# Wide query/key and feed-forward products, a moved weight split and a reordered stretch in a layer kernel

## What was changed

The first query/key sums of chunks 0 and 1 are made in one product of 256 columns each instead of two of 128 ("QT" goes), and wait for both tiles; a small product ("KEEP") stands ahead of them. Two splits of weights go from GpSimd to VectorE, and one small addition goes from ScalarE to GpSimd. In "D2" the products high x high and high x low become one of 512 columns into the two halves of a bank, which VectorE adds in two steps. "ST" 6 to 8 stand together, ahead of "TANH" 4 and 5, and "GATE" 4 moves behind "PV" 0 to 2. The branch of "F2" for tiles outside BY_ROWS is met by no tile.

```diff
-    order = [("XT0", 0), ("XT0", 1)] + [("QT", i, t) for t in range(2) for i in (0, 1)]
-    order += [("QA", i, 1, 0) for i in (0, 1)] + [("QA", i, 0, 0) for i in (2, 3)]
+    order = [("XT0", 0), ("XT0", 1), ("KEEP", 7)]
+    order += [("QA", i, a, 0) for a in (0, 1) for i in (0, 1)] + [("QA", i, 0, 0) for i in (2, 3)]
     order += [("QA", i, 0, 1) for i in (0, 1)]
...
-    order += [("ST", 5)] + d2(0, 3) + [("F2", u, 3) for u in PAIRED]
-    order += [("ST", 6), ("TANH", 4), ("GATE", 4), ("ST", 7), ("TANH", 5), ("ST", 8)]
-    order += bias(0, 1) + pv(0, 1, 2)
+    order += [("ST", 5)] + d2(0, 3) + [("F2", u, 3) for u in PAIRED] + st(2)
+    order += [("TANH", 4), ("TANH", 5)] + bias(0, 1) + pv(0, 1, 2) + [("GATE", 4)]
...
         def sums_in_psum(u):
-            return [bank[:, k, 0:E] for k in home[("F2", u, 0)]]
+            if u in BY_ROWS:
+                return [bank[:, k, 0:E] for k in home[("F2", u, 0)]]
+            return bank_of("F2", u, 0)[:, 0:E], bank_of("F2", u, 0)[:, E:2 * E]
...
             def rsqrt(b):
-                if b == 1:
-                    pool.wait_ge(veps_act, 1)
-                else:
-                    pool.wait_ge(mv_done, 2 * b + 2)
-                    nc.gpsimd.tensor_scalar(veps[:, 2 * b:2 * b + 2], mv[:, 2 * b:2 * b + 2, 1], EPS, None,
-                                            ALU.add).then_inc(veps_pool, 1)
-                    pool.wait_ge(veps_pool, b - 1)
+                pool.wait_ge(mv_done, 2 * b + 2)
+                nc.gpsimd.tensor_scalar(veps[:, 2 * b:2 * b + 2], mv[:, 2 * b:2 * b + 2, 1], EPS, None,
+                                        ALU.add).then_inc(veps_pool, 1)
+                pool.wait_ge(veps_pool, b)
...
-            pool.wait_ge(xn_done, 2)
-            for q in range(2):
-                pool.wait_ge(wqk_hi, q + 1)
-                nc.gpsimd.tensor_tensor(quarter(wql, 0, q), as_loaded(0, q), quarter(wqh, 0, q).bitcast(f32),
-                                        ALU.subtract).then_inc(wqk_lo, 1)
             rsqrt(1)
...
-            act.wait_ge(mv_done, 4)
-            nc.scalar.activation(veps[:, 2:4], mv[:, 2:4, 1], ACT.Copy, bias=EPS).then_inc(veps_act, 1)
             high_wqk(1)
...
             apply_tile(1, 2)
+            low_wqk(0)
             norm_stats(1)
             norm_mean(1)
+            low_wqk(1)
             low_first(0)
...
-                    if u in PAIRED:
-                        nc.vector.scalar_tensor_tensor(yh[:, u % 2, :], spot("F2", u), 0.5, b2s[:],
-                                                       ALU.mult, ALU.add).then_inc(yh_done, 1)
-                        continue
                     one, other = sums_in_psum(u)
                     nc.vector.scalar_tensor_tensor(yh[:, u % 2, :], other, 0.5, b2s[:],
                                                    ALU.mult, ALU.add).then_inc(yh_side, 1)
-                    dve.wait_ge(yh_side, u - BY_ROWS[0] + 1)
+                    dve.wait_ge(yh_side, u - EARLY + 1)
                     nc.vector.scalar_tensor_tensor(yh[:, u % 2, :], one, 0.5, yh[:, u % 2, :],
                                                    ALU.mult, ALU.add).then_inc(yh_done, 1)
...
-                    return cols.stop // P if cols.stop <= SQ else KC * (cols.stop // SQ - 1) + kc + 1
+                    return 2 if cols.stop <= SQ else KC * (cols.stop // SQ - 1) + kc + 1
...
-                elif s[0] == "QT":
-                    pe.wait_ge(wqk_hi, s[1] + 1)
-                    project(("QK", 0, s[1]), s[2] * P, P, passes=((0, 0),), first=s[2] == 0, last=False)
...
-                    todo = [(fc, a, b) for fc in (2 * part, 2 * part + 1) for a, b in ((0, 0), (0, 1), (1, 0))]
-                    for n, (fc, a, b) in enumerate(todo):
+                    todo = [(fc, low) for fc in (2 * part, 2 * part + 1)
+                            for low in ((False, True) if fc < FC - 1 else (True, False))]
+                    for n, (fc, low) in enumerate(todo):
                         for half in range(2):
                             u = PAIRED[(half + turn) % 2]
                             rows, c = slice(64 * half, 64 * half + 64), (u % 4) * P
-                            m = nc.tensor.matmul(spot("F2", u), (hTh, hTl)[a][rows, fc, c:c + P], w2s[rows, fc, b, :],
-                                                 start=(turn, part, n) == (0, 0, 0),
-                                                 stop=(turn, part) == (0, 3) and n == len(todo) - 1)
+                            if low:
+                                m = nc.tensor.matmul(bank_of("F2", u, 0)[:, 0:E], hTl[rows, fc, c:c + P],
+                                                     w2s[rows, fc, 0, :], start=False, stop=False)
+                            else:
+                                m = nc.tensor.matmul(bank_of("F2", u, 0), hTh[rows, fc, c:c + P],
+                                                     w2s[rows, fc].rearrange("p a e -> p (a e)"),
+                                                     start=(turn, part, n) == (0, 0, 0),
+                                                     stop=(turn, part) == (0, 3) and n == len(todo) - 1)
```

More of the change, by code:

```diff
@@ L263, in layer_kernel @@
             sem(n) for n in ("stats_done", "mv_done", "veps_done", "rstd_done", "xn_done"))
-        veps_pool, veps_act = sem("veps_pool"), sem("veps_act")
+        veps_pool = sem("veps_pool")
         xt_made, xt_hi, xt_lo = sem("xt_made"), sem("xt_hi"), sem("xt_lo")
@@ L322, in place @@
                         upper = kind == "F2" and late and s[1] in BY_ROWS and k == home[s][1]
-                        taken[k].append((s[:2], (yh_side, s[1] - BY_ROWS[0] + 1) if upper else (done, value)))
+                        taken[k].append((s[:2], (yh_side if upper else done, value)))
             for n, s in enumerate(order):
@@ L1002, in _ @@
                     end = (1, 0) if s[1] >= 2 else (0, 1)
-                    project(("QK", 0, s[1]), 0, SQ, passes=(s[2:],), first=s[2:] == (0, 0) and s[1] >= 2,
-                            last=s[2:] == end)
+                    project(("QK", 0, s[1]), 0, SQ, passes=(s[2:],), first=s[2:] == (0, 0), last=s[2:] == end)
                 elif s[0] == "QK":
@@ L1136, in _ @@
                     wait_free(s)
[L1137 to L1141, removed]
+                    if u in BY_ROWS:
+                        for n, (fc, a, b) in enumerate([(fc, a, b) for fc in fs for a, b in ((0, 0), (0, 1), (1, 0))]):
+                            for half, dst in enumerate(sums_in_psum(u)):
+                                rows = slice(64 * half, 64 * half + 64)
+                                m = nc.tensor.matmul(dst, (hTh, hTl)[a][rows, fc, c:c + P], w2s[rows, fc, b, :],
+                                                     start=part == 0 and n == 0, stop=part == 3 and n == 5)
+                        if part == 3:
+                            m.then_inc(f2_made, 1)
+                        continue
+                    for fc in fs:
+                        for low in ((False, True) if fc < FC - 1 else (True, False)):
+                            if low:
+                                m = nc.tensor.matmul(bank_of("F2", u, 0)[:, 0:E], hTl[:, fc, c:c + P], w2s[:, fc, 0, :],
+                                                     start=False, stop=False)
+                            else:
+                                m = nc.tensor.matmul(bank_of("F2", u, 0), hTh[:, fc, c:c + P],
+                                                     w2s[:, fc].rearrange("p a e -> p (a e)"),
+                                                     start=fc == 0, stop=fc == FC - 1)
                     if part == 3:
```

## The program it belongs to

```python
x = L0_attn_query                       # 4 x 256 x 256, f32
xn = _layernorm(x, axis=-1)
# attention over 16 heads of 16: mixed = xn @ Wqkv.T; softmax(q k^T / 4) v; @ Wproj.T + bproj
s = _L0_attn_ref(xn, ..., Wqkv, Wproj, bproj)
# feed-forward: gelu(xn @ proj1.T + b1) @ proj2.T + b2, 1024 hidden units
g = _silu(_L0_ffn_ref(xn, proj1, b1, proj2, b2, ...))
return x + s * g
```

## Baseline

| what | value |
|---|---|
| median of 3 runs | 115.35 us (115.22 to 117.14) |
| the profiled execution's own time | 117.14 us |
| its span | 115.3 us |
| TensorE (PE) busy | 110.5 us, 96% |
| VectorE (DVE) busy | 82.5 us, 72% |
| ScalarE (ACT) busy | 76.4 us, 66% |
| GpSimd (POOL) busy | 71.8 us, 62% |
| chain that ended last, on PE | 93% |
| granted TensorE clock | 1.0 over the span |

### Its profile

One profiled execution on the slowest core, in us unless ns is written; L12 is line 12 of the kernel. 1 busy time (PEld: TensorE's weight loads), 2 busy tenths in 40 slices (PEclk: granted clock), 3 DMA queues, 4 the chain that ended last, 5 costly groups with the idle time before them and its releaser, 6 DMA issues.

```text
span 115.3 us, 3226 instructions
## 1 busy us (share of the span) xinstructions
PE 110.5 (96%) x1240; PEld 91.6 (79%) x1240; DVE 82.5 (72%) x153; ACT 76.4 (66%) x114; POOL 71.8 (62%) x95
## 2 busy tenths in 40 slices
PE   5999999999999999999999999999999999999980
PEld 5489999869888998899888889994976958576660
DVE  0784887443978989895797899014949678999761
ACT  5253696473787850097887986989978798799000
POOL 4371649509889960079777766999999202467480
PEclk9999999999999999999999999999999999999999
DMA  3999956465523564664000000900000000020214
GB/s 89 318 387 387 311 168 201 145 210 200 202 58 83 175 210 139 196 203 134 9 8 9 0 0 26 343 0 1 13 8 6 6 0 6 0 91 6 91 48 137
DMA packets 9779, 13.32 MB, mean 116 GB/s; under 512 B 2468, under 2 KB 5156, under 8 KB 9636
## 3 DMA queue, kind: packets, MB, share of 16 engines
q1 hardware_dynamic: 9204, 12.82, 33.9%
q10 hardware_dynamic: 560, 0.30, 0.9%
HBM read 5.51 MB, written 1.05 MB: 57 GB/s over the span
## 4 chain that ended last, share of the span: by engine, by line
PE 93%; DMA 2%; DVE 2%; POOL 1%; issue 0%; POOLq 0%
PE bank L1077 33%; PE bank L946 19%; PE bank L1156 13%; PE bank L1104 8%; PE bank L1090 7%; PE bank L1123 5%; PE bank L1140 5%; DMA xs<-x 2%; PE bank L1167 2%; PE bank L991 1%; PE bank L982 1%; POOL rstd L497 1%; DVE bank L915 0%; DVE stats L732 0%; DVE fin L926 0%
## 5 line engine op out<-in xcount | busy, mean ns | idle before, releaser
L831 DVE TENSOR_REDUCE negm<-bank 128x4 f32<-128x1024 f32 x32 | 37.9, 1220 | 7.8 <-PE bank L1090 7.7
L557 POOL TENSOR_TENSOR hTl<-hG,hTh 128x512 fp32r<-128x512 f32 x16 | 20.3, 1294 | 5.4 <-ACT hTh L682 5.2
L695 ACT ACTIVATE PT<-bank 128x1024 f32<-128x1024 f32 x16 | 15.7, 1027 | 2.5 <-PE bank L1104 2.5
L676 ACT ACTIVATE hG<-bank,b1s 128x512 f32<-128x512 f32 x16 | 10.7, 682 | 6.8 <-PE bank L1077 6.8
L1090 PEld LDWEIGHTS bank<-ks,qs 48*128 48x128 f32 x128 | 11.7, 186 | 2.0
L1090 PE MATMUL bank<-ks,qs 48*128 48x256 f32 x128 | 12.9, 279 | 0.0
L1077 PE MATMUL bank<-w2s,hTh 64*128 64x512 f32 x64 | 11.9, 398 | 0.0
L1104 PE MATMUL bank<-qs,ks 50*128 50x256 f32 x128 | 11.1, 292 | 0.0
L1077 PE MATMUL bank<-xTh,w1l 64*128 64x512 f32 x64 | 11.1, 392 | 0.0
L1077 PE MATMUL bank<-xTh,w1h 64*128 64x512 f32 x64 | 10.9, 416 | 0.0
L1104 PEld LDWEIGHTS bank<-qs,ks 50*128 50x128 f32 x128 | 8.9, 186 | 2.4 <-issue 0.8
(11 more groups left out here) (118 smaller groups left out, 271.0 us busy)
## 6 DMA issues: line engine op xcount, KB each, us to landing
qs<-stage SPq DMA_DIRECT2D x24, 128.0 KB, 3.0
ks<-stage SPq DMA_DIRECT2D x24, 128.0 KB, 2.9
w_raw<-w SPq DMA_DIRECT2D x1, 1024.0 KB, 8.3
w_in_place<-w SPq DMA_DIRECT2D x1, 1024.0 KB, 11.5
xb<-x SPq DMA_DIRECT2D x1, 1024.0 KB, 5.1
wqkv_raw<-wqkv SPq DMA_DIRECT2D x3, 256.0 KB, 3.5
xs<-x SPq DMA_DIRECT2D x3, 256.0 KB, 5.8
out<-fin SPq DMA_DIRECT2D x6, 128.0 KB, 1.9
```

The lines of the kernel that those rows point to most:

```text
L557: nc.gpsimd.tensor_tensor(hTl[:, n % FC, :], hG[:, n % FC, :], hTh[:, n % FC, :].bitcast(f32), ALU.subtract).then_inc(h_lo, 1)
L676: nc.scalar.activation(hG[:, f, :], bank_of(*s), ACT.Gelu, bias=b1s[:, f:f + 1]).then_inc(gelu_done, 1)
L695: nc.scalar.activation(exp_of(w), scores_of(*s), ACT.Exp).then_inc(exp_done, 1)
L831: nc.vector.tensor_reduce(negm[:, j, :, s[1] % 2, b, :], scores_of(*s), axis=AX.X, op=ALU.max, negate=True).then_inc(max_done, 1)
```

## Timing with the edit

The edit cost 0.57% of the run time.

| | kernel before | kernel after |
|---|---|---|
| median, 11 runs each, taken together | 115.74 us | 116.27 us |
| ratio, with its 95% interval | 1 | 1.0057 (1.0034 to 1.0080) |
| profiled execution: own time | 117.14 us | 116.08 us |
| profiled execution: span | 115.3 us | 114.3 us |

The change made the kernel slower by 0.57%, about 0.66 us: within 2%, but above the range of 114.8 to 115.9 us, where a gain of 0.05 us was forecast. The ratio compares fast executions alone, as some of either kernel take about 2 us more, so it is not the quotient of the two medians. The two profiled executions can't be set side by side as they are: executions of one and the same kernel differ in whether TensorE makes its first products at 0.22 or at 0.12 us each, and the first trace of the kernel before is of the first sort, the trace after of the second.

What follows compares the result with a forecast made beforehand. The prediction took TensorE to bound the kernel, busy 110.5 of 115.3 us. Its terms, -0.3 at the start, -0.15 in the pair and +0.4 behind it, summed to about -0.05 us: 115.3 us, between 114.8 and 115.9 us.

Steps and rivals of the forecast that it cites:

- The step that failed at the start: First query/key sums: four 256-column products for eight of 128 save about 0.87 us, start 0.55 us later; net 0.3 us earlier.
- The step that failed beside it: At the start, VectorE takes about 0.8 us of weight subtractions from GpSimd, ending before TensorE needs them: counted as nothing.
- the mechanism: Behind the paired feed-forward product, VectorE's second pass (0.42 us a tile) holds the first context product's bank: 0.4 us lost.
- 0.15 forecast: In the paired second feed-forward product, the wide form takes 5.60 us against 5.76 us: 0.15 us saved.
- the new order: Moved exps, tanh and gate keep ScalarE's work the same and its slack takes them: no cost counted.
- The rival that was named: TensorE's wait ahead of the first products delays its 0.22-to-0.12 us pace step, ending at 117.8 us; over 2% slower: 4%.

## Looking back

### Why the prediction was wrong, and what costs the 0.66 us

Forecast was 115.3 us with nothing gained or lost; the kernel became 0.57% slower (0.34% to 0.80%), about 0.66 us.

**What costs it.** Two parts of the change cost the time: a second pass of VectorE over the sums of tiles 4 and 5, and the moved work of the start (two weight splits on VectorE, one small addition on GpSimd). The second pass, added alone, made the kernel 0.59% slower (0.22% to 0.96%), and its trace shows the 0.38 us that TensorE waits for it ahead of the first context product, as with the whole change. The moved work, alone, made it 0.56% slower (0.33% to 0.79%), and 0.73% (0.13% to 1.33%) when run again. Widening the first products alone gave 0.9998 and reordering the exps, tanh and gate alone 1.0007: no difference.

The two losses sum to 1.15%, twice the whole, and the excess of 0.58% is a little more than their intervals allow (about 0.5% either way together). The traces show a part of it in a place that no edit touches. The last store landed 2.26 us after its issue with the second pass alone, and 2.28 and 2.32 us after it with the moved work alone, but 1.88 us in both traces of the kernel before and 1.71 us with the whole change. Without these 0.4 us the two parts would cost some 0.3 and 0.25 us (an estimate from single traces), together near the whole. Why the store lands later was not found, so how the two parts split the 0.66 us is not known.

**The step that failed at the start: eight narrow products at 0.22 us each, and so 0.87 us saved by four wide ones.** The 0.22 us came from an execution in which TensorE still ran at half pace until about 10 us. In a second trace of the same kernel, the sort that its median of 115.35 us belongs to, the eight took 1.03 us, 0.13 us each. The four wide ones took 0.55 us, so 0.48 us was saved and not 0.87; they started 0.34 us later: 0.14 us gained, not 0.3. The difference between a 128- and a 256-column product (0.13 and 0.12 us) is nil, as the prediction read. The granted clock reads 1.0 over both traces, but their records of it start late: the first entry, full clock, begins at 10.29 us in the first trace of the kernel before, at 6.25 us in the second and at 4.58 us in the trace of the changed kernel, and the time ahead of it is counted as full. The products at 0.22 us lie ahead of that entry, those at 0.13 us behind it. The Trainium skill, "TensorE: Matmul & The Clock Gate" (Part 1: The HAM clock gate), says that the array runs at 1.2 GHz until activity releases it to 2.4 GHz and that how many products come first varies from run to run; the paces of 0.22 and 0.12 us and the places of the first entries agree with that.

**The step that failed beside it: VectorE's added splits and the moved addition "count nothing", as TensorE needs their results later.** With the whole change TensorE waited 0.26 us for a low part near 10.6 us, which turned a lead of 0.19 us at the second block's transposes into a lag of 0.09 us at the third's. With the moved work alone the same wait is there in the trace that starts at the quick pace, and none in the other. What the prediction did not look at is what arrives by DMA near 48 us. TensorE comes to the first transposed scores just as the rows of maxima land: the kernel before reached them at 48.53 us without a wait. With the whole change TensorE waited 0.34 us there, with the changed start alone 0.59 us, with the moved work alone 0.48 and 0.93 us. Without the moved work it waited 0, 0, 0.02, 0.12, 0.23 and 0.67 us. So the place has no slack, and the waits are longer with the moved work, but the two sets overlap. How work moved near 6 us would make data land later near 48 us was not found. The rows are made no later: in all ten traces that have this order of work, ScalarE's queue began to issue them 7.51 to 7.56 us ahead of TensorE's last scores before that place. The eight issues then took 5.44 to 5.86 us, beside those of the stacked queries and keys on another queue; the three traces with 5.86 us have the longest waits (0.59, 0.67 and 0.93 us), and one of the three has no moved work. That link stays open, and that the moved work costs time is shown by its two ratios alone.

**Behind the pair the mechanism was right.** The second pass holds the bank of the first context product: forecast at 0.4 us, measured 0.38 us between scores and context product in the whole change, and the same with the second pass as the only change. The Trainium skill, "PSUM — Partial Sum Buffer" (PSUM bank collisions raise a hardware error), says that two engines must not access one bank and quadrant at once, whichever columns they touch; by it even a read of the other half would have held the product back, which no run here tried. The wide products saved 0.10 us, against 0.15 forecast (77.04 against 77.14 us at the scores behind).

**A term was missing: the new order was put at nothing, as ScalarE's slack takes the moved exps, tanh and gate.** The gate is VectorE's, and its slack was not looked at. Alone, the order costs nothing (1.0007, and VectorE still waits 0.83 us for the sums of tile 6). With the second pass beside it the slack is gone: VectorE came to gate 4, now ahead of those sums, 0.42 us later, and gate 4 fell on an add of GpSimd and took 0.95 us instead of 0.41; the read of the sums came late, and the fourth context product 0.2 us later. With the pair and order changed and the old start, TensorE ended 0.47 us late: 0.10 us saved by the wide products, 0.40 us lost ahead of the first context product and 0.17 us here.

The forecast was a sum of tenths, and what it missed adds up to 1.0 us by single traces: 0.16 us at the start, 0.26 us for the low part, 0.34 us at the maxima, 0.20 us at the gate and 0.05 us of the wide products. The runs show less (0.66 us), and their median lies 0.4 us above the range. The rival that was named, a later change of pace, did not happen: in the trace after the quick pace is there at 6.75 us, and of the traces that start slowly the one with the new start alone has its first entry of full clock at 10.49 us, those with the old first products at 10.29 to 10.59 us.

### What to carry to other kernels

Take the pace of a short stage from an execution whose own time is near the median, and look at more than one trace before an early stage is priced. In a kernel that is 95% busy on one engine, list every place where that engine arrives just as another's result or a transfer lands; a change that moves work elsewhere can be paid there. When parts of a change are run alone, compare the ends of the traces too: here a store that no edit touched differed by 0.4 us, and the losses of the parts did not add up. A wider accumulation that saves instructions but needs a second read of its bank costs the length of that read where the bank is wanted next.

### What the runs showed of the hardware

- Paired products of 64 rows: 512 columns once cost little less than 256 columns twice; over the whole pair the wide form saved 0.10 us of some 5.8.
- One VectorE operation on two f32 tiles in SBUF (a gate) took 0.41 us, and 0.95 us where an add of GpSimd had begun 0.11 or 0.12 us before it (two traces). Where both began together (two cases), the gate took 0.41 us and the add 1.00 us instead of some 0.75.
- The issue of a small transfer took 0.50 us while a single issue of the other queue lasted 0.8 to 1.4 us, and 0.66 us where both queues issued one after another.
- The last store, 128 KB, landed between 1.71 and 2.32 us after its issue; kernels that do the same work there differed, and two traces of one kernel agreed to 0.04 us, in both cases that there are.
